# Edge counting without GpSimd, a Gram matrix from its upper blocks, and full gathers in the last memory tile

**Trace summary.** One profiled execution on the slowest core, in us unless ns is written; L12 is line 12 of the kernel. 1 busy time (PEld: TensorE's weight loads), 2 busy tenths in 40 slices (PEclk: granted clock), 3 DMA queues, 4 the chain that ended last, 5 costly groups with the idle time before them and its releaser, 6 DMA issues. The chain is left out here.

```text
span 2548.4 us, 32031 instructions
## 1 busy us (share of the span) xinstructions
PE 2219.1 (87%) x9444; PEld 1322.5 (52%) x9445; DVE 1388.4 (54%) x3843; ACT 750.1 (29%) x1737; POOL 837.8 (33%) x881
## 2 busy tenths in 40 slices
PE   8876889899899899999768898899999994999993
PEld 4333444444444444444314444799999541777771
DVE  4688338778778778779656112566666322000002
ACT  1012213323323323333222210466666210222220
POOL 0023227666676666667730000111110003111113
PEclk9988899999999999999898999899999995999996
DMA  4011139999999999999992033524422031322424
GB/s 137 10 42 76 79 133 382 358 373 344 363 375 341 364 371 345 368 374 371 261 240 101 1 114 104 152 80 124 125 78 78 26 121 44 125 103 103 166 101 133
DMA packets 152590, 483.29 MB, mean 190 GB/s; under 512 B 21908, under 2 KB 22580, under 8 KB 152368
## 3 DMA queue, kind: packets, MB, share of 16 engines
q0 software_dynamic: 99696, 354.10, 39.2%
q1 hardware_dynamic: 52800, 128.08, 15.4%
HBM read 445.44 MB, written 36.66 MB: 189 GB/s over the span
## 5 line engine op out<-in xcount | busy, mean ns | idle before, releaser
L536 POOL DMA_INDIRECT m_ring<-in_table,m_rows_at x640 | 644.7, 1007 | 332.0 <-PE m_acc L781 169.5
L781 PE MATMUL m_acc<-m_ring,m_diag 128*128 128x512 f32 x1280 | 614.6, 632 | 107.4 <-ACT m_diag L703 107.4
L781 PEld LDWEIGHTS m_acc<-m_ring,m_diag 128*128 128x128 f32 x1280 | 249.0, 200 | 443.5 <-issue 268.2
L596 DVE CUSTOM_DVE_ANT_0 m_ring<-m_ring,m_coming,m_part 128x512 f32<-128x512 f32 x640 | 442.1, 750 | 59.3 <-DMA m_ring<-in_table,m_rows_at 49.5
L703 ACT ACTIVATE m_diag<-ident,m_inner 128x128 f32<-128x128 f32 x640 | 219.6, 394 | 136.8 <-DVE m_inner L596 136.0
L1220 PE MATMUL a_psT<-v,a_pT 128*128 128x128 f32 x1600 | 199.7, 280 | 4.7 <-ACT a_pT L1310 0.5
L1220 PEld LDWEIGHTS a_psT<-v,a_pT 128*128 128x128 f32 x1600 | 184.6, 192 | 23.1 <-ACT a_pT L1310 23.0
L1764 PEld LDWEIGHTS e_psU<-e_rowsT,x_w 128*128 128x128 f32 x1472 | 170.4, 194 | 14.1 <-issue 14.1
L1764 PE MATMUL e_psU<-e_rowsT,x_w 128*128 128x128 f32 x1472 | 170.8, 278 | 2.8 <-DMA x_w<-in_we 1.7
L1773 PE MATMUL e_psY<-x_w,e_hT 128*128 128x512 f32 x368 | 161.7, 592 | 0.0
L680 ACT ACTIVATE m_qz<-m_psQ,m_bq 128x128 f32<-128x128 f32 x80 | 29.2, 366 | 448.4 <-PE m_psQ L757 448.4
(11 more groups left out here) (301 smaller groups left out, 2747.6 us busy)
## 6 DMA issues: line engine op xcount, KB each, us to landing
x_w<-in_we SPq DMA_DIRECT2D x16, 2048.0 KB, 11.5
a_mask<-edge_masks SPq DMA_DIRECT2D x40, 320.0 KB, 2.9
a_cnt<-edge_counts SPq DMA_DIRECT2D x40, 320.0 KB, 2.9
m_ring<-in_table,m_rows_at POOLq DMA_INDIRECT x640, 6.3
qk_parts<-p_parts SPq DMA_DIRECT2D x32, 320.0 KB, 4.2
a_k<-qk_parts SPq DMA_DIRECT2D x32, 320.0 KB, 7.6
edge_shares<-shareT SPq DMA_DIRECT2D x10, 640.0 KB, 2.9
m_share<-edge_shares SPq DMA_DIRECT2D x10, 640.0 KB, 7.2
```

The costliest lines, as they stand in the source:

```text
L536: pool.indirect_dma_start(ring[0:n, slot, :], None, ins["table"], bass.IndirectOffsetOnAxis(rows_at[0:n, h, k:k + 1], 0)).then_inc(s_land[ ...
L596: dve.tensor_tensor_reduce(ring[:, slot, 0:D], ring[:, slot, 0:D], coming[:, t % 2, :], part[:, b, k:k + 1], 0.0, ALU.mult, ALU.add, inner ...
L781: pe.matmul(acc[:, :], diag[:, h % 2 * TOPK + k, :], ring[:, nth % RING, D:2 * D], start=h + k == 0, stop=h * TOPK + k == HEADS * TOPK - 1 ...
```

**Starting point.**

| | us |
|---|---|
| profiled execution, its own time | 2549.92 |
| its span | 2548.4 |
| TensorE busy | 2219.1 (87%) |
| VectorE busy | 1388.4 (54%) |
| ScalarE busy | 750.1 (29%) |
| GpSimd busy | 837.8 (33%) |
| first and last start of a one-hot product (L436) | 86.1 and 274.3 |
| one copy of a count table out of PSUM on ScalarE (L349) | 1.24 |
| first and last start of a memory gather (L536) | 365.8 and 1306.0 |
| granted TensorE clock, mean | 0.936 of full |

**Task.**

```python
xn = layernorm(x)
# gnn: mean over the in-edges, linear mixing over all nodes
deg = max(segment_sum(1, dst), 1)
neigh_mean = segment_sum(xn[src], dst) / deg
h = xn @ W_self.T + neigh_mean @ W_neigh.T + bias          # then layernorm, gamma, beta
# mix: (X W_theta')' (X W_v') needs only the Gram matrix X'X
kv = (xn @ W_theta.T).T @ (xn @ W_v.T)
mix = mean(xn @ W_v.T) + xn @ kv / (n * sqrt(512))
x = x + gnn + mix
# memory: 8 heads, the best 8 of 65536 rows each; w_d, w_u are gathered table rows
s1t, i1 = top_k(q1 . keys[:, 0], 8);  s2t, i2 = top_k(q2 . keys[:, 1], 8)
scores, best = top_k(s1t + s2t, 8)
vals = relu(x . w_down[indices]) * softmax(scores)
x = x + sum(vals * w_up[indices])
# second layer: edge attention with a softmax over each node's in-edges, dense mixing, experts
```

**Patch.** GpSimd's loop over the count tables is gone. ScalarE writes the 16-bit counts straight from PSUM and a second activation from PSUM writes the mask, as Relu(1e30 - 1e30 count), so with the other sign; the second layer's queries, its minimum and its exponential change sign accordingly. One-hots have two sets of four buffers, one for even and one for odd tiles, and counts and masks two buffers each. The Gram matrix is summed in its upper blocks alone, and TensorE turns six blocks to fill in the lower ones. The product for the mean, and the addition of the mean and beta to x, move from the stage's end to before the counting. The gathers of the last memory tile take 128 rows in place of 112.

```diff
-            with pool.Fori(0, NT // 2) as j:
-                for b in range(2):
-                    t = j * 2 + b
-                    pool.wait_ge(s["cnt_out"], t + 1)
-                    wait_alone(c, pool, s["stored"], t * 32)
-                    pool.tensor_copy(cnt16[:, :], cnt[:, b, :]).then_inc(s["cnt16"], 1)
-                    pool.tensor_scalar(mask[:, :], cnt[:, b, :], 0.0, NEG, ALU.is_equal, ALU.mult).then_inc(s["cnt16"], 1)
+            pool.memset(unlinked[:, :], -NEG).then_inc(s["unlinked"], 1)
...
+            dve.wait_ge(s["w"], 64)
+            dve.wait_ge(s["sum"], 1)
+            dve.tensor_tensor(beta[:, :], beta[:, :], psT[:, 1, :], ALU.add).then_inc(s["mean"], 1)
+            dve.drain()
+            dve.tensor_tensor(c.x[:, :, :], c.x[:, :, :], beta[:, :].unsqueeze(1).to_broadcast([P, NT, D]), ALU.add)
...
-                        dve.wait_ge(s["hot_free"], (before + i) * 4 + (j + 1))
-                        dve.tensor_scalar(hot_dst[:, j, :], node_id[0:EC, 0:P], shifted[:, j % 2, at], None, ALU.is_equal)
-                        dve.tensor_scalar(hot_src[:, j, :], node_id[0:EC, :], edges[:, j % 2, at], None,
-                                          ALU.is_equal).then_inc(s["hot"], 1)
+                        dve.wait_ge(s[f"hot_free{b}"], (before + i) * 4 + (j + 1))
+                        dve.tensor_scalar(hot_dst[:, b, j, :], node_id[0:EC, 0:P], shifted[:, j % 2, at], None, ALU.is_equal)
+                        dve.tensor_scalar(hot_src[:, b, j, :], node_id[0:EC, :], edges[:, j % 2, at], None,
+                                          ALU.is_equal).then_inc(s[f"hot{b}"], 1)
...
-                    act.wait_ge(s["cnt16"], t * 2 - 2)
                     act.wait_ge(s["share"], t - 1)
-                act.activation(cnt[:, b, :], C2[b][:, 0:NP], ACT.Copy, accum_out=deg[:, b:b + 1]).then_inc(s["cnt_out"], 1)
+                    act.wait_ge(s[f"stored{b}"], t * 16 - b * 16)
+                act.activation(cnt16[:, b, :], C2[b][:, 0:NP], ACT.Copy, accum_out=deg[:, b:b + 1]).then_inc(s["cnt_out"], 1)
+                act.activation(mask[:, b, :], C2[b][:, 0:NP], ACT.Relu, bias=unlinked[:, :], scale=NEG).then_inc(s["masked"], 1)
...
-                    mm = pe.matmul(psB[:, m, :], rows[:, b, m * P:(m + 1) * P], rows[:, b, :], start=first and b == 0,
+                    mm = pe.matmul(psB[:, m, m * P:D], rows[:, b, m * P:(m + 1) * P], rows[:, b, m * P:D], start=first and b == 0,
...
+            for n in (3, 2, 1):
+                for m in range(n):
+                    mm = pe.transpose(FLIP[n][:, m * P:(m + 1) * P], gram[:, m, n * P:(n + 1) * P], c.ident[:, :])
+                mm.then_inc(s["flip"], 1)
...
+                if i == KC:
+                    pe.wait_ge(s["bar"], 1)
+                    for k in range(KC):
+                        mm = pe.matmul(psT[:, 1, :], xbar[:, k, :], wv[:, k, :], start=k == 0, stop=k == KC - 1)
+                    mm.then_inc(s["sum"], 1)
...
-            pe.wait_ge(s["cnt_out"], NT)
-            pe.wait_ge(s["turned_out"], 3 * NT)
-            pe.wait_ge(s["bar"], 1)
-            for k in range(KC):
-                mm = pe.matmul(psT[:, 1, :], xbar[:, k, :], wv[:, k, :], start=k == 0, stop=k == KC - 1)
-            mm.then_inc(s["mm"], 1)
+            pe.wait_ge(s["masked"], NT)
...
-                n = P if t < NT - 1 else LAST_ROWS
...
-                        pool.indirect_dma_start(ring[0:n, slot, :], None, ins["table"],
-                                                bass.IndirectOffsetOnAxis(rows_at[0:n, h, k:k + 1], 0)).then_inc(s_land[slot], 16)
+                        pool.indirect_dma_start(ring[:, slot, :], None, ins["table"],
+                                                bass.IndirectOffsetOnAxis(rows_at[:, h, k:k + 1], 0)).then_inc(s_land[slot], 16)
```

More of the change, by code:

```diff
@@ L153, in stage_prepare @@
         zero = sb("zero", [P, D], BF16)
-        hot_dst, hot_src = sb("hot_dst", [EC, 4, P], BF16), sb("hot_src", [EC, 4, NP], BF16)
-        cnt, cnt16, mask, share, shareT = sb("cnt", [P, 2, NP]), sb("cnt16", [P, NP], U16), sb("mask", [P, NP], BF16), sb("share", [P, NP]), sb("shareT", [P, NT, P])
-        deg, rdeg = sb("deg", [P, 2]), sb("rdeg", [P, 2])
+        hot_dst, hot_src = sb("hot_dst", [EC, 2, 4, P], BF16), sb("hot_src", [EC, 2, 4, NP], BF16)
+        cnt16, mask, share, shareT = sb("cnt16", [P, 2, NP], U16), sb("mask", [P, 2, NP], BF16), sb("share", [P, NP]), sb("shareT", [P, NT, P])
+        deg, rdeg, unlinked = sb("deg", [P, 2]), sb("rdeg", [P, 2]), sb("unlinked", [P, 1])
         psB, psT = ps("psB", [P, 6, D]), ps("psT", [P, 2, D])
         names = ("tail", "x0", "x", "edges_in", "w", "ahead", "id0", "id", "ones", "zero", "const", "edge_f", "ends", "edge_tr",
-                 "edges", "bounds", "rows", "tr", "tdone", "gram", "gdone", "gout", "bar", "mm", "ev", "mean", "near", "nout",
-                 "hot", "hot_free", "cnt", "cnt_out", "cnt16", "deg", "share", "turned", "turned_out", "stored", "kept")
+                 "edges", "bounds", "rows", "tr", "tdone", "gram", "gout", "flip", "flipped", "bar", "sum", "mm", "ev", "mean", "near", "nout",
+                 "hot0", "hot1", "hot_free0", "hot_free1", "cnt", "cnt_out", "masked", "deg", "share", "turned", "turned_out",
+                 "stored0", "stored1", "kept", "unlinked")
         s = {n: c.sem("p_" + n) for n in names}
         block = st.enter_context(nc.Block())
+        FLIP = {1: psB[:, 5, 0:P], 2: psT[:, 0, 0:2 * P], 3: psT[:, 1, 0:3 * P]}
         C2 = [psB[:, 3 * b:3 * b + 3, :].rearrange("p a n -> p (a n)") for b in range(2)]
@@ L180, in _ @@
                 sp.dma_start(keys[64 * i:64 * i + 64, :, :], ins["keysT"][i]).then_inc(s["ahead"], 16)
[L181 to L188, removed]
+            with sp.Fori(0, NT // 2) as j:
+                for b in range(2):
+                    t = j * 2 + b
+                    sp.wait_ge(s["cnt_out"], j * 2 + (b + 1))
+                    sp.dma_start(c.counts[bass.ds(t, 1), :, :].rearrange("a p n -> p (a n)"), cnt16[:, b, :]).then_inc(s[f"stored{b}"], 16)
+                    sp.wait_ge(s["masked"], j * 2 + (b + 1))
+                    sp.dma_start(c.masks[bass.ds(t, 1), :, :].rearrange("a p n -> p (a n)"), mask[:, b, :]).then_inc(s[f"stored{b}"], 16)
+                    wait_alone(c, sp, s["turned_out"], j * 6 + (3 * b + 3))
+                    sp.dma_start(c.shares[bass.ds(t, 1), :, :, :].rearrange("u p a n -> p (u a) n"), shareT[:, :, :]).then_inc(s["kept"], 16)
+            for b in range(2):
+                sp.wait_ge(s[f"stored{b}"], 16 * NT)
             sp.wait_ge(s["kept"], 16 * NT)
@@ L279, in _, with one_hots @@
             bar.then_inc(s["bar"], 1)
+            dve.wait_ge(s["w"], 64)
[3 more added lines that the diff above has]
+            dve.tensor_tensor(c.x[:, :, :], c.x[:, :, :], beta[:, :].unsqueeze(1).to_broadcast([P, NT, D]), ALU.add)
             dve.wait_ge(s["bounds"], 1)
-            done = dve.alloc_register("groups_done")
-            dve.reg_mov(done, 0)
-            def one_hots(t):
+            done = [dve.alloc_register(f"groups_done{b}") for b in range(2)]
+            for b in range(2):
+                dve.reg_mov(done[b], 0)
+            def one_hots(t, b):
                 first = dve.value_load(bounds[0:1, bass.ds(t, 1)], min_val=0, max_val=NG - 1)
                 many = dve.value_load(bounds[0:1, bass.ds(t + NT, 1)], min_val=1, max_val=NG // 2)
-                before = dve.snap(done)
+                before = dve.snap(done[b])
                 dve.drain()
@@ L292, in one_hots @@
                         at = bass.ds(first + i * 2 + j // 2, 1)
-                        dve.wait_ge(s["hot_free"], (before + i) * 4 + (j + 1))
-                        dve.tensor_scalar(hot_dst[:, j, :], node_id[0:EC, 0:P], shifted[:, j % 2, at], None, ALU.is_equal)
-                        dve.tensor_scalar(hot_src[:, j, :], node_id[0:EC, :], edges[:, j % 2, at], None,
-                                          ALU.is_equal).then_inc(s["hot"], 1)
-                dve.reg_add(done, done, many)
+                        dve.wait_ge(s[f"hot_free{b}"], (before + i) * 4 + (j + 1))
+                        dve.tensor_scalar(hot_dst[:, b, j, :], node_id[0:EC, 0:P], shifted[:, j % 2, at], None, ALU.is_equal)
+                        dve.tensor_scalar(hot_src[:, b, j, :], node_id[0:EC, :], edges[:, j % 2, at], None,
+                                          ALU.is_equal).then_inc(s[f"hot{b}"], 1)
+                dve.reg_add(done[b], done[b], many)
             def degrees(t, b):
@@ L303, in degrees @@
                 dve.reciprocal(rdeg[:, b:b + 1], rdeg[:, b:b + 1]).then_inc(s["deg"], 1)
-            one_hots(0)
-            one_hots(1)
+            one_hots(0, 0)
+            one_hots(1, 1)
             degrees(0, 0)
@@ L309, in _ @@
                 for b in range(2):
-                    one_hots(k * 2 + b)
+                    one_hots(k * 2 + b, b)
                     degrees(k * 2 + (b - 1), 1 - b)
```

(70 more changed lines are left out.)

**After the run.** The kernel now needs 3.1% less time.

The changed kernel takes 2468.43 us (median of 4 runs, 2465.56 to 2472.86) against 2549.53 us for the kernel before (now the median of 4, 2543.26 to 2559.88): a ratio of 0.9687 (95% interval 0.966 to 0.9714). The profiled execution's span is 2471.3 us, 77.1 us less than before.

A forecast was written before the change was run, and what follows sets the result against it. VectorE and TensorE nearly even bound edge counting, except while GpSimd works; the last memory tile's gathers, with full DMA engines, are on the path. 2552 - 30 - 6 - 6 - 28 = 2482 us, 8 in 10 between 2455 and 2520.

The forecast's parts named there:

- GpSimd holds VectorE up; removing it gives 30 us net: Edge counting: GpSimd's mask pass stretches a one-hot from 0.25 to 4.54 us; taking GpSimd out gains 30 us net.
- the whole excess of the slow destination one-hots, 36 us: Edge counting: 184 one-hots average 445 ns, some 36 us above 0.25 us each; this should go.
- gave back a part: Edge counting: TensorE near its limit, and ScalarE's mask pass before the evacuation, about 1.2 us a tile, reduce the gain.
- The last tile runs like the others at 128 rows, 28 us: Last memory tile: 64 gathers on the path run like full tiles' at 128 rows, nearly 28 us less.
- 1.44 us or less: Last memory tile: time of one 128-row gather, against 1.79 us for one of 112 rows.
- The strongest way to the other side: equal rows of padded nodes: Last memory tile: padded rows reading one table row cause slowness; gathers 50 us longer, kernel 2575 us; slower overall 0.05.
- The Gram matrix, 6 us net: Gram products: 2,048 to 1,280 columns a tile, of 37.5 us busy; net gain 6 us after some 4 us cost.
- the 4 us for mirroring the blocks and for the earlier mean product: Gram matrix term: mirroring blocks and the earlier mean product cost some 4 us.
- The end of the counting stage, 6 us: End of edge counting: the mean product (5.8 us) and its waits leave the path, 6 us less.

**Why the prediction was right.**

The forecast was 2482 us within 2455 to 2520; the measured time is 2468.43 us. The main cause of the gain is two things of about the same size, and the forecast had both: GpSimd no longer holds up VectorE in edge counting, which shortens the one-hot products by 33.5 us, and the last memory tile's gathers of 128 rows run at 400 GB/s where those of 112 rows ran at 256, which shortens the memory stage by 27.7 us. The Gram matrix gives 11.9 us and the end of the counting stage 5.0 us.

- **GpSimd holds VectorE up; removing it gives 30 us net.** The forecast took the whole excess of the slow destination one-hots, 36 us, and gave back a part: a full TensorE, and about 1.2 us a tile because ScalarE's new mask pass stands ahead of the evacuation that the share transposes wait for. Right in the mechanism, and 33.5 us in size. With GpSimd's two passes put back as idle work that nobody waits for, the kernel took 2500.89 us, 32.5 us more, and one-hots of 4.51 us came back. With one set of one-hot buffers the kernel took 2471.55 us, so the second set is not a part of it. TensorE's account shows both terms: it waits 35.0 us less for one-hots and 10.0 us more ahead of the share transposes. But 36 less ten times 1.2 is 24, and the forecast doesn't say what makes it 30. The missing part is a term that it did not have: TensorE's own instructions took 8.7 us less, at a granted clock of 0.95 in place of 0.86. That the net came so close is in part luck. The Trainium skill ("SBUF — State Buffer", "SBUF: two separate sides") says that VectorE, in certain modes, and GpSimd share a port pair that one of them holds for a whole instruction while the other blocks. The trace agrees: before the change a pass from 241.86 us of 4.83 us and a one-hot from 242.21 us of 4.54 us end within 0.1 us of each other; which mode VectorE was in no run here shows.

- **The last tile runs like the others at 128 rows, 28 us.** Right: 27.7 us between the two profiles, and 30.7 us in the timed runs when 112 rows alone were put back (2499.09 us). The rate went further than the 365 GB/s that the forecast had read for the full tiles, to 400. That reading includes a stop: in two of the 40 slices of its 80 us the rate was 107 and 39 GB/s, and over the window the gathers' queue was busy 95.1%. One gather takes 1.32 us, within the forecast's "1.44 us or less"; GpSimd's issuing alone takes 1.25 us of it.

- **The strongest way to the other side: equal rows of padded nodes.** It fell. Gathering 112 rows in a full tile, without padded nodes, dropped the rate there to 268 GB/s from 354. What is slow is the 112-row gather. In the windows read, each of the 16 DMA engines moved about 7 data packets a gather instead of 8, and all stayed full, so the packets themselves took longer: 80 us x 16 engines x 102.7% / 4988 data packets = 264 ns, against 80 x 16 x 101.2% / 7798 = 166 ns (data packets are those of the gathers' queue less the small ones). The Trainium skill ("DMA: Bandwidth & Descriptors", "The descriptor swizzle") says that in a transfer to 128 partitions each engine writes through one memory port of its own. Whether a transfer to 112 partitions keeps that pairing no run here shows, and why its packets take longer stays open.

- **The Gram matrix, 6 us net.** Right in its direction, but about twice as large: 11.9 us, or 11.6 with the stretch behind it. Two sizes were off. The forecast counted some 10 us for the products, saying that narrow ones save less than their share. Their stretch (12.7 to 52.1 us before, 12.7 to 40.6 after) is 11.5 us shorter, 0.71 of what it was. It also holds four transposes a tile of 128 columns each, which have not changed; with them the columns fall from 2,560 to 1,792 a tile, to 0.70. So the narrow products saved their whole share, or nearly. The larger miss is the 4 us for mirroring the blocks and for the earlier mean product, which came to nothing. From the last product of the sum to the first with the finished matrix it is 2.5 us with the mirroring, 2.9 without, since ScalarE copies 1.43 us of blocks out ahead of it in place of 2.06. The mean product (3.6 us) widens the gap between the products with W_v and those with W_theta by 2.5 us, since TensorE had waited there for ScalarE; and the gap from the latter to the first one-hot product shrinks from 3.0 to 1.0 us, because the change also lets counting start before ScalarE has copied the last of kv out. The whole stretch grew by 0.3 us.

- **The end of the counting stage, 6 us.** The forecast took the mean product (5.8 us) and its waits off the path there. Right: 5.0 us, of which the next stretch took 2.7 us back. The products with W_neigh account for 1.5 of these: they took 35.4 us from first to last start where they had 33.9, and their longest record is 1061 ns, not 593. The mean granted clock was 0.89 there (240 to 270 us), so a part of it at the lower level of 1.2 GHz, after a stretch in which TensorE was busy 20.02 of 30 us; before, those products (300 to 330 us) had the full 2.4 GHz. Before, the mean product had stood first in that place, with records of 888 ns in the mean where the same records take 592 in their new place: a part of the low clock passed from it to the products with W_neigh.

With the Gram term as measured the sum would have been 2476 us.

**What to carry to other kernels.**

When one engine's instructions show two durations, look at what else ran in the long ones: an engine that nobody waits for can still be on the critical path by blocking another, and then moving its work to a busier engine can pay, as it did here. A gather to fewer partitions moves fewer bytes and can still take longer; compare its time with that of a full one before trimming rows. Before crediting a second buffer set, take it away by itself.

**What the runs showed of the hardware.**

In the last memory tile a gather of 112 rows of 4 KB took 1.80 and 1.63 us in two profiled runs (256 and 282 GB/s), where one of 128 rows took 1.32 us, with all 16 DMA engines full in each. While GpSimd ran a pass of 4.8 us over a 128 x 1280 table, a one-hot of VectorE that otherwise takes 0.25 us took 4.5 us. With 112-row gathers alone put back the kernel's time spread over 2485.35 to 2509.78 us in five runs, against 2465.56 to 2472.86 us in four for the change.
